# Row-major attention scores as single-bank pieces in three rotating banks, transposed scores in two fixed bank pairs

**Trace summary.** The page is one execution under the profiler, slowest core; times in us unless marked ns, Lnnn a source line. Parts: engine busy times, 40 slices in busy tenths (PEclk is TensorE's granted clock), DMA queues, the critical chain, the costliest instruction groups (busy, mean ns, idle before and its releaser), DMA issues.

```text
span 3598.0 us, 46281 instructions
## 1 busy us (share of the span) xinstructions
PE 3024.8 (84%) x16760; PEld 1278.5 (36%) x16760; DVE 2408.5 (67%) x3667; ACT 1706.0 (47%) x2260; POOL 515.0 (14%) x615
## 2 busy tenths in 40 slices
PE   4599999799975887569999979998578998998895
PEld 1233333366651222223333336665312222222224
DVE  7777777255547998867777725555877777777743
ACT  1066666533215886116666643321116656656672
POOL 5211111100001232521111110000400000000001
PEclk8699999899986999769999989999759999999997
DMA  3301110000000000231011000000420110110000
GB/s 85 102 18 26 26 26 10 1 1 0 0 10 0 0 1 1 67 93 25 19 26 26 9 1 1 0 0 5 113 65 18 29 31 18 29 31 18 17 5 28
DMA packets 63357, 88.36 MB, mean 25 GB/s; under 512 B 10968, under 2 KB 38232, under 8 KB 62424
## 3 DMA queue, kind: packets, MB, share of 16 engines
q1 hardware_dynamic: 63176, 85.92, 9.8%
HBM read 59.94 MB, written 22.54 MB: 23 GB/s over the span
## 4 chain that ended last, share of the span: by engine, by line
PE 36%; ACT 12%; DVE 5%; issue 5%; POOL 2%; SPq 0%; DMA 0%; DVEq 0%; POOLq 0%; ACTq 0%
ACT e_t L689 10%; PE psum L600 10%; PE psum L473 7%; PE psum L775 6%; PE psum L580 6%; PE psum L764 3%; DVE m_max L494 2%; PE psum L609 1%; PE psum L468 1%; ACT o_t L677 1%; PE psum L263 1%; DVE q_stack L1297 1%; PE psum L946 1%; DVE h_tok L231 0%; POOL small L244 0%
## 5 line engine op out<-in xcount | busy, mean ns | idle before, releaser
L494 DVE TENSOR_REDUCE m_max<-psum 128x8 f32<-128x1024 f32 (+4 forms) x1152 | 1325.9, 1165 | 526.6 <-PE psum L473 494.2
L689 ACT ACTIVATE e_t<-psum 128x1024 f32<-128x1024 f32 (+3 forms) x1280 | 1087.8, 894 | 652.4 <-PE psum L580 651.6
L473 PE MATMUL psum<-k_stack,q_stack 96*128 96x512 bf16 (+3 forms) x3328 | 697.7, 320 | 162.1 <-ACT e_t L689 120.4
L580 PE MATMUL psum<-q_stack,k_stack 120*128 120x512 bf16 (+4 forms) x2560 | 667.0, 351 | 4.8 <-DVE m_max L494 1.0
L600 PE MATMUL psum<-e_t,v_all 128*9 128x512 f32 (+3 forms) x5120 | 587.6, 531 | 17.5 <-POOL e_t L712 8.7
L775 PE MATMUL psum<-h_t,k_stack 128*128 128x512 f32 x1024 | 465.4, 598 | 7.9 <-DVE e_t L863 7.9
L473 PEld LDWEIGHTS psum<-k_stack,q_stack 96*128 96x128 bf16 x3328 | 252.6, 101 | 554.5 <-ACT e_t L689 322.4
L904 ACT ACTIVATE e_t<-psum 128x512 f32<-128x512 f32 x256 | 152.1, 597 | 496.6 <-PE psum L775 496.6
L863 DVE TENSOR_TENSOR e_t<-e_t,psum 128x512 f32<-128x512 f32 x256 | 175.4, 688 | 288.4 <-ACT e_t L904 286.8
L580 PEld LDWEIGHTS psum<-q_stack,k_stack 97*128 97x128 bf16 (+1 forms) x2560 | 195.9, 97 | 484.0 <-issue 256.7
L712 POOL TENSOR_SCALAR_AFFINE_SELECT e_t<-e_t 128x512 f32<-128x512 f32 x256 | 163.1, 637 | 937.6 <-ACT e_t L689 937.0
(11 more groups left out here) (161 smaller groups left out, 2327.0 us busy)
## 6 DMA issues: line engine op xcount, KB each, us to landing
q_stack<-q_dram SPq DMA_DIRECT2D x144, 192.0 KB
q_dram<-q_parts SPq DMA_DIRECT2D x120, 128.0 KB, 2.3
k_stack<-k_dram SPq DMA_DIRECT2D x48, 192.0 KB
k_stack<-k_dram SPq DMA_DIRECT2D x96, 48.0 KB
k_stack<-in_w SPq DMA_DIRECT2D x2, 2048.0 KB, 14.2
k_dram<-k_parts SPq DMA_DIRECT2D x24, 128.0 KB
q_stack<-m_t SPq DMA_DIRECT2D x64, 48.0 KB
q_stack<-in_zero_rows SPq DMA_DIRECT2D x3, 768.0 KB
```

Source lines behind the costliest of these rows:

```text
L473: ins = pe.matmul(psum[:, 2 * slot + j, o0:o0 + w], q_stack[0:SROWS, head, qt * P:(qt + 1) * P], k_stack[0:SROWS, k_head, k0:k0 + w], star ...
L494: dve.tensor_reduce(dst, src, AX.X, ALU.max).then_inc(score_free, 1)
L580: ins = pe.matmul(psum[:, 2 * slot + j, off:CH], k_stack[0:rows, k_head, kt * P:(kt + 1) * P], q_stack[0:rows, head, q0:(h + 1) * CH], sta ...
L689: act.activation(e_t[:, k % 2, 2 * p:2 * p + 2, off:CH], psum[:, 2 * slot:2 * slot + 2, off:CH], ACT.Exp).then_inc(e_ready, 1)
```

**Old kernel.**

| What | before |
|---|---|
| median of 3 runs | 3597.48 us (3597.42 to 3604.11) |
| the profiled execution, its time | 3599.65 us |
| its span | 3598.0 us |
| TensorE products, busy | 3024.8 us (84%) |
| VectorE, busy | 2408.5 us (67%) |
| ScalarE, busy | 1706.0 us (47%) |
| reductions of row-major scores (L494) | 1152, 1325.9 us busy, 526.6 us idle before them |
| exponentials (L689) | 1280, 1087.8 us busy, 652.4 us idle before them |
| row-major scores (L473) | 697.7 us busy, 162.1 us idle before, most released by the exponentials |

**Task.**

```python
scores = jnp.einsum('bqhd,bkhd->bhqk', q, k) * scale        # causal
scores = jnp.where(causal[None, None], scores, jnp.finfo(scores.dtype).min)
probs = jax.nn.softmax(scores, axis=-1)
attn = jnp.einsum('bhqk,bkhd->bqhd', probs, v)
...
s_blk = jnp.einsum('bhqd,bhkd->bhqk', q, k_blk) * scale     # ring
m = jnp.max(s_blk, axis=-1, keepdims=True)
e = jnp.exp(s_blk - m)
num = num + jnp.einsum('bhqk,bkhd->bhqd', e, v_blk)
den = den + jnp.sum(e, axis=-1, keepdims=True)
```

**Modification.** A row-major piece is now one head's 512 columns in one bank instead of two heads' 1024 columns in a slot of two: 40 pieces in a causal unit (20 before) and 64 in a ring unit (32 before), each with its own reduction. The pieces rotate through banks 0 to 2, which they share with the turned outputs and the maxima. Transposed scores go to banks 3 and 4 (first pair) and 5 and 6 (second pair). A third place for pieces stands behind the weighted sums of a step, the outputs are normalised one step earlier in VectorE's order, and the two halves of a unit use separate reciprocals.

```diff
-    for pair in range(HPG // 2):
+    for s in range(HPG):
...
-            out += [(pair, [(qt, c * CH, CH, False)]) for qt in range(TPB) for c in range(CPB)]
+            out += [(s, [(qt, c * CH, CH, False)]) for qt in range(TPB) for c in range(CPB)]
...
     def place(kind, n):
+        nonlocal uses
+        bank = uses % 3
+        uses += 1
+        banks[kind, n] = (bank,) + last.get(bank, ("none", 0))
+        last[bank] = (kind, n + 1)
...
-            for p in range(2):
-                place("exp", 2 * (u * n_k + k) + p)
-                spent_e += cost_e[2 * k + p]
+            for part, share in ((0, 0.25), (1, 0.25), (2, 0.5)):
+                spent_k += cost_k[k] * share
...
+            if u and k == late_o:
+                place("output", 2 * u - 1)
+            if k == o_at:
+                place("output", 2 * u)
+            if u < units - 1 and k == m_at:
+                place("maxima", u + 1)
...
-            EARLY = 8 if causal else 12
+            EARLY = 16 if causal else 24
...
+            def take_bank(pe, kind, n):
+
+                bank, last, count = banks[kind, n]
+                if last == "score":
+                    pe.wait_ge(score_free, count)
+                if last == "output":
+                    pe.wait_ge(norm_done, count)
+                if last == "maxima":
+                    pe.wait_ge(mt_copied, count)
+                return bank
...
-                slot, reduced, taken = slots["score", n]
-                if reduced:
-                    pe.wait_ge(score_free, reduced)
-                if taken:
-                    pe.wait_ge(e_ready, taken)
+                bank = take_bank(pe, "score", n)
...
-                    for j in range(2):
-                        head, k_head = heads_of(g, pair, j)
-                        ins = pe.matmul(psum[:, 2 * slot + j, o0:o0 + w], q_stack[0:SROWS, head, qt * P:(qt + 1) * P],
-                                        k_stack[0:SROWS, k_head, k0:k0 + w], start=not diagonal,
-                                        stop=not diagonal or i == len(blocks) - 1)
+                    ins = pe.matmul(psum[:, bank, o0:o0 + w], q_stack[0:SROWS, head, qt * P:(qt + 1) * P],
+                                    k_stack[0:SROWS, k_head, k0:k0 + w], start=not diagonal,
+                                    stop=not diagonal or i == len(blocks) - 1)
...
-                src = psum[:, 2 * slot:2 * slot + 2, 0:m * w].rearrange("p s (m w) -> p s m w", w=w)
+                src = psum[:, bank, 0:m * w].rearrange("p (m w) -> p m w", w=w)
                 dve.tensor_reduce(dst, src, AX.X, ALU.max).then_inc(score_free, 1)
...
-                slot, reduced, taken = slots["exp", 2 * (NK * u + k) + p]
+                n = 2 * (NK * u + k) + p
                 if k == p == 0:
                     pe.wait_ge(m_in[g], n_mdma * 16 * (b + 1))
-                if reduced:
-                    pe.wait_ge(score_free, reduced)
-                if taken:
-                    pe.wait_ge(e_ready, taken)
+                if n >= 2:
+                    pe.wait_ge(e_ready, n - 1)
...
-                    ins = pe.matmul(psum[:, 2 * slot + j, off:CH], k_stack[0:rows, k_head, kt * P:(kt + 1) * P],
+                    ins = pe.matmul(psum[:, 3 + 2 * p + j, off:CH], k_stack[0:rows, k_head, kt * P:(kt + 1) * P],
...
                 pe.wait_ge(o_evac, CPB * u + h + 1)
-                pe.wait_ge(mt_copied, min(u + 1 + h, U))
-                pe.wait_ge(norm_done, CPB * u + h)
+                bank = take_bank(pe, "output", CPB * u + h)
...
                             weigh(pe, *((u, k - 1) if k else (u - 1, NK - 1)))
+                        for n in range(*done_by[u, k, 2]):
+                            score_pe(pe, n)
...
-                        reduces(*done_by[u, k, 0])
-                        if u and k == LATE_O + 1:
+                        for part in range(3):
+                            reduces(*done_by[u, k, part])
+                        if u and k == LATE_O:
                             normalise_dve(dve, u - 1, 1, olink)
-                        if k == O_AT + 1:
+                        if k == O_AT:
                             normalise_dve(dve, u, 0, olink)
-                        reduces(*done_by[u, k, 1])
```

More of the change, by code:

```diff
@@ L57, in score_pieces @@
     out = []
-    for pair in range(HPG // 2):
+    for s in range(HPG):
         if causal:
[L60 to L64, removed]
+            out += [(s, [(qt, qt * P, P, True) for qt in range(4 * i, 4 * i + 4)]) for i in range(2)]
+            out += [(s, [(qt, 0, CH, False)]) for qt in range(4, TPB)]
+            out += [(s, [(3, 0, 3 * P, False)]), (s, [(7, CH, 3 * P, False)])]
+            out += [(s, [(2, 0, 2 * P, False), (6, CH, 2 * P, False)]), (s, [(1, 0, P, False), (5, CH, P, False)])]
         else:
-            out += [(pair, [(qt, c * CH, CH, False)]) for qt in range(TPB) for c in range(CPB)]
+            out += [(s, [(qt, c * CH, CH, False)]) for qt in range(TPB) for c in range(CPB)]
     return out
@@ L75, in max_column, with score_plan @@
     return at[0], (at[1] - at[0] if len(at) > 1 else 1)
-def score_plan(causal, pieces, ksteps, early, units):
+def score_plan(causal, pieces, ksteps, early, units, late_o, o_at, m_at):
     n_s, n_k = len(pieces), len(ksteps)
-    cost_s = [2 * sum(x[2] for x in blocks) * 1.05 + 130 for _, blocks in pieces]
-    cost_e = [2 * (CH - (max(0, kt * P - h * CH) if causal else 0)) * 0.84 + 100 for h, kt in ksteps for _ in range(2)]
-    done_by, slots, last, n_slot = {}, {}, {}, 0
+    cost_s = [sum(x[2] for x in blocks) * 1.05 + 140 for _, blocks in pieces]
+    cost_k = [CH - (max(0, kt * P - h * CH) if causal else 0) + 100 for h, kt in ksteps]
+    done_by, banks, last, uses = {}, {}, {}, 0
@@ L96, in score_plan @@
+        last[bank] = (kind, n + 1)
+    for n in range(n_s):
+        place("score", n)
+    place("maxima", 0)
+    for n in range(n_s, n_s + early):
         place("score", n)
     for u in range(units):
-        first = (u + 1) * n_s + early
-        spent_s = spent_e = 0.0
-        n = first
+        n = first = (u + 1) * n_s + early
+        spent_s = spent_k = 0.0
         for k in range(n_k):
-            for p in range(2):
-                place("exp", 2 * (u * n_k + k) + p)
-                spent_e += cost_e[2 * k + p]
+            for part, share in ((0, 0.25), (1, 0.25), (2, 0.5)):
+                spent_k += cost_k[k] * share
@@ L105, in score_plan @@
                 start = n
-                while n < first + n_s and spent_s + cost_s[n % n_s] / 2 <= spent_e / sum(cost_e) * sum(cost_s):
+                while n < first + n_s and spent_s + cost_s[n % n_s] / 2 <= spent_k / sum(cost_k) * sum(cost_s):
                     spent_s += cost_s[n % n_s]
                     n += 1
-                if (k, p) == (n_k - 1, 1):
+                if (k, part) == (n_k - 1, 2):
                     n = first + n_s
-                done_by[u, k, p] = (min(start, units * n_s), min(n, units * n_s))
@@ L112, in score_plan @@
-                for m in range(*done_by[u, k, p]):
+                done_by[u, k, part] = (min(start, units * n_s), min(n, units * n_s))
+                for m in range(*done_by[u, k, part]):
                     place("score", m)
-    return done_by, slots
+            if u and k == late_o:
[4 more added lines that the diff above has]
+                place("maxima", u + 1)
+    place("output", 2 * units - 1)
@@ L116, in macaron_kernel @@
+    return done_by, banks
 def macaron_kernel(nc, t, out):
@@ L288, in attention @@
             NS = len(pieces)
-            EARLY = 8 if causal else 12
+            EARLY = 16 if causal else 24
             M_AT = 8 if causal else 12
-            done_by, slots = score_plan(causal, pieces, ksteps, EARLY, U)
+            done_by, banks = score_plan(causal, pieces, ksteps, EARLY, U, LATE_O, O_AT, M_AT)
             n_mdma = 1 if causal else HPG
@@ L310, in attention @@
             v_seq = TPB * v_stride
-            MISC, PV = 6, 7
+            PV = 7
             weights_in, rows_in, later_in = signals("attn_w", "weights rows later_in")
@@ L452, in heads_of @@
                 return head, g if causal else head
+            def take_bank(pe, kind, n):
[7 more added lines that the diff above has]
+                return bank
             def score_pe(pe, n):
-                u, (pair, blocks) = n // NS, pieces[n % NS]
+                u, (s, blocks) = n // NS, pieces[n % NS]
                 b, g = divmod(u, GROUPS)
@@ L459, in score_pe @@
                     pe.wait_ge(stack_in[g], 6 * 16 * (b + 1))
-                slot, reduced, taken = slots["score", n]
-                if reduced:
-                    pe.wait_ge(score_free, reduced)
-                if taken:
-                    pe.wait_ge(e_ready, taken)
+                bank = take_bank(pe, "score", n)
                 diagonal = blocks[0][3]
+                head, k_head = heads_of(g, 0, s)
                 if diagonal:
```

(41 more changed lines are left out.)

**Predicted.** The prediction took a loop through TensorE and ScalarE to bound the ring step, and VectorE the openings. Its sum was 3597 - 90 (ring) - 65 (causal) + 12 (openings) = 3454 us, between 3380 and 3545 us.

**After the run.** The kernel now needs 4.7% less time.

| What | before | after |
|---|---|---|
| median | 3597.81 us (4 runs) | 3428.97 us (4 runs, 3427.74 to 3431.97) |
| ratio, 95% interval | | 0.9528 (0.9512 to 0.9545) |
| span of the profiled execution | 3598.0 us | 3426.3 us |
| each causal attention, first reduction to last output | 537.7 and 538.0 us | 512.1 and 512.1 us |
| ring attention, the same | 901.7 us | 787.1 us |

The change takes 168.8 us off the median. The ring gives 114.7 us of it, the two causal attentions 25.6 and 25.9; the 5.5 us that are left of the 171.7 us between the spans lie outside the three attentions and were not traced to a cause.

A forecast was written before the change was run, and what follows sets the result against it.

The forecast's parts named there:

- The main mechanism: Ring attention: a TensorE-ScalarE loop bounds each step at 3.29 us; the change cuts it, giving steps of 2.9 us.
- a term of its own for the openings: Opening pieces of the three attentions, bound by VectorE: predicted to cost some 12 us more.
- the causal term: Causal attentions: a unit falls from 32.2 to about 30 us, 2 us in 31 units, 65 us less.
- The ring's term: Ring attention: a unit falls from 54.4 to 48.4 us, 6 us less in about 15 units, 90 us.
- VectorE's price: Halved reductions pay VectorE's fixed cost twice as often: a ring step's reductions go from 2.45 to 2.74 us.
- The way to a slower kernel: TensorE's in-order stream still starves VectorE, whose 170 us of added busy time lengthens the kernel: 3770 us; slower: 9%.

**Why the prediction was right in direction and range, and which terms were off.**

The forecast was 3454 us (3380 to 3545); the kernel takes 3428.97 us, 25 us less. The main mechanism held, and every term of the sum was off. The forecast had a term of its own for the openings, the stretches ahead of an attention's first exponential in which VectorE works through the first pieces. Without them the ring gained 118.0 us (90 forecast) and the two causal attentions 55.4 us (65); the openings cost 7 us (12), and 5.5 us outside the attentions had no term. It is in part luck that the total came this near: the causal term's error of 10 us hides a part of the ring's 28.

**The main cause, as forecast for the ring: a loop between TensorE and ScalarE was cut.** When row-major pieces and transposed pairs shared three rotating slots, the second piece of a ring step had to wait for an exponential of the same step, and the weighted sums and the next step stood behind it in TensorE's order: 3.29 us a step. With pieces and pairs in banks of their own a step takes 2.82 us. A run that kept the new banks and piece sizes and only had TensorE wait again for that exponential took 797.6 us for the ring's steady part (from the first exponential to the last reduction), against 700.6 us without the wait, both without the new place for pieces behind the weighted sums, and 798.5 us in the kernel before. A run that put back every wait of the shared slots, again with the new banks and pieces, took 3643.28 us, against 3453.01 us without them: 190 us, all of the gain and more, with 37.3 and 37.4 us of it in the steady parts of the causal attentions. Half-size pieces add nothing by themselves: under the old waits they take 1.2% longer than the kernel before. They make the split possible, since fixed pairs with whole pieces in the one slot left over took 4075.16 us.

**The ring's term, 90 us, was too small: 118.0 us measured, 114.7 with the opening.** What was mis-sized is the expected step of 2.9 us and the unit of 48.4 us (6 us less than before); they are 2.82 and 46.4 us. The place for pieces behind the weighted sums, which the prediction did not price, is worth 22.1 us there and is most of the miss: without it the step is 2.91 us and the unit 48.0 us, close to the forecast.

**VectorE's price was overrated.** The prediction charged 2.74 us a step from the record of one 512-column reduction, 0.686 us, and 12 us for the three openings. Records of reductions that follow each other overlap, and the openings show the true distance (start, duration, count), before and after, in the ring:

```profile
2624.01 21.59 DVE L494 TENSOR_REDUCE m_max<-psum 128x8 f32<-128x1024 f32 x19 [18.08 <-PE psum L473]
```

```profile
2569.05 16.24 DVE L506 TENSOR_REDUCE m_max<-psum 128x4 f32<-128x512 f32 x27 [18.12 <-PE psum L484]
```

18 distances of 1024 columns are 21.59 - 1.224 us, 1.131 us each; 26 of 512 are 16.24 - 0.684 us, 0.598 us each. Halving a piece costs 2 x 0.598 - 1.131 = 0.065 us on a busy VectorE, not 2 x 0.686 - 1.224 = 0.15 us. So four reductions need about 2.4 us of the 2.82, and TensorE, which by the records is busy for all of the 400 us read in the ring after, binds the step. The openings cost 1.9, 1.9 and 3.3 us, 7 us instead of 12.

**The causal term, 65 us, was too large: 55.4 us measured, 51.5 with the openings.** The forecast took 2 us and a little off each of 31 units, 32.2 to about 30 us (2 us in 31 units are 62). The gain of a unit came out as forecast: from the first exponential of one unit to that of the next it is 32.02 us before and 30.02 us after. What was mis-sized is the number of units that gain: 14 of the 16 in each attention. The first takes 33.2 and 34.1 us before and 33.3 us after, and the last takes 0.6 us longer than before. In the first unit TensorE's granted clock is still coming up from the opening: over its first 10 us it was 0.80 and 0.71 before and 0.62 and 0.61 after; what this costs was not taken apart. What bounds a later causal unit is mainly TensorE, idle by the records for 8 us of 300; with the reductions of off-diagonal blocks reading half their columns such a unit still took 29.53 us, so VectorE has a small share.

**The way to a slower kernel, VectorE's idle time staying as it is, did not come about.** It was idle ahead of reductions for 27% of the ring's stretch before and is for 12% now, because TensorE, which fed it too late, no longer waits.

The Trainium skill says on its page "Perfetto Trace Analysis", section "Optimizing Tensor Performance" (Matmuls): "Independent matmul groups should rotate through different PSUM banks so the ACT/DVE evacuation of one overlaps the next group's matmuls". The traces agree, with a limit: the groups rotated before as well, and rotating groups of two different readers through the same slots is what tied TensorE to ScalarE, at 0.39 us a ring step (2.91 us without the wait on the exponential, 3.30 with it, on the new banks).

**What to carry to other kernels.**

Give products that different engines read their own places in PSUM: in a common rotation a product can wait for the other reader, and an engine that runs in order carries that wait to everything behind it. Keep more than one place for each of them: with whole pieces in a single slot the same split took 13% longer than the kernel before. Splitting tiles to make room is cheap where the reading engine is kept busy; price it by the distance between starts in a full stretch, not by a record's length. And look for a step's dead time of the reading engine (here the weighted sums) and give it work: that was worth another 22 us in the ring, and nothing in the causal attentions.

**What was not expected of the hardware.**

Two VectorE reductions in a row start closer together than one of them lasts in the records: 0.598 us against 0.684 for 512 columns of PSUM, 1.131 against 1.224 for 1024. The two distances give 1.04 ns a column and 0.065 us a reduction.

The Trainium skill's page "Perfetto Trace Analysis", section "Optimizing Scalar/DVE Operations", states an overhead of about 125 ns for a VectorE operation on PSUM, and about twice that in the profiled length. The openings here show half of that between reductions in a row, 65 ns, and the measurement decides; that the length in the records holds more than the engine's own time (about 150 ns over the columns' share) agrees in kind.

TensorE's records understated its waits: in a ring step before they showed 0.31 us of idle time, and in the ring 49.7 us of 500, about a tenth; without the wait alone the step was 0.38 us shorter (2.91 against 3.29 us), and with the new place as well the work went through in 46.4 instead of 54.4 us a unit, 15% less. The ends of its pipelined products are modelled, so the distance between the starts of steps was the safer reading.
